# A graph layer with routed experts: start of the first batch and order of the last outputs

## The diff under test

Batch 0's x is loaded by one transfer of 1 MB instead of three parts, its adjacency in two halves. The router's rows and bias come by one broadcast to all partitions, issued behind x of batch 1, and the turning on TensorE with its copies goes. The warm-up ahead of the products has 22 rounds instead of 6. In the third aggregation the score moves behind six products of the last quarter. The last two outputs are no longer copied to SBUF (but for one chunk, which goes to `junk`): statistics and affine read PSUM. The second stage starts with batches 15 and 14, and the rows of x for its first two places are loaded earlier, into the two stage slots. The diff is cut to its core.

```diff
+        order = [B - 1, B - 2] + list(range(B - 2))
+        early = {B - 1: [t_bank[c][:, :] for c in range(C)],
+                 B - 2: [o_bank[c][:, :] for c in range(C - 1)] + [junk[:, :]]}
+
+        def row_slot(p):
+
+            return X0 + p - 2 if p >= 2 else OUT0 + B - 2 + p
...
-            sp.dma_start(router_cols[:, :, :].rearrange("p c e -> p (c e)"), router_w).then_inc(loaded_router, 16)
-            for t, cs in enumerate(parts0):
-                cols = slice(cs.start * H, cs.stop * H)
-                sp.dma_start(slot(x_stage, cs.start, cs.stop - cs.start), x_by4[0, :, cols]).then_inc(loaded_x0[t], 16)
-                sp.dma_start(slot(a_stage, cs.start, cs.stop - cs.start), adj_by4[0, :, cols]).then_inc(loaded_a0[t], 16)
+            sp.dma_start(slot(x_stage), x_by4[0]).then_inc(loaded_x0, 16)
+            for t in range(2):
+                sp.dma_start(slot(a_stage, 2 * t, 2), adj_by4[0, :, t * 2 * H:(t + 1) * 2 * H]).then_inc(loaded_a0[t], 16)
             sp.dma_start(slot(x_stage1), x_by4[1]).then_inc(loaded_x1, 16)
+            sp.dma_start(router_rows[:, :], router.partition_broadcast(P)).then_inc(loaded_router, 16)
             sp.dma_start(slot(a_stage1), adj_by4[1]).then_inc(loaded_a1, 16)
-            sp.dma_start(rb[:, :], router_b.partition_broadcast(P)).then_inc(loaded_bias, 16)
...
+            sp.wait_ge(xlo_done, C * B)
+            sp.wait_ge(xsum_done, B)
+            load_rows(0)
+            sp.wait_ge(alo_done, C * B)
+            load_rows(1)
 
             sp.wait_ge(t_full, C * B)
             sp.wait_ge(loaded_w_last, 16)
-            load_rows(0)
-            load_rows(1)
+            load_rows(2)
+            load_rows(3)
...
-            for c in range(C):
-                chunk_hi(xhi0, x_stage, c, loaded_x0[min(c, 2)], xhi_done)
-                chunk_hi(ahi0, a_stage, c, loaded_a0[min(c, 2)], ahi_done)
-                if c == 1:
-                    spread_router(0)
-            for c in range(1, C):
-                spread_router(c)
+            for c in range(3):
+                chunk_hi(xhi0, x_stage, c, loaded_x0, xhi_done)
+            for c in range(2):
+                chunk_hi(ahi0, a_stage, c, loaded_a0[0], ahi_done)
+            chunk_hi(xhi0, x_stage, 3, loaded_x0, xhi_done)
+            for c in range(2, C):
+                chunk_hi(ahi0, a_stage, c, loaded_a0[1], ahi_done)
...
-            keep(B - 2)
-            keep(B - 1, last=True)
+
+            act.wait_ge(racc_done, E * B)
+            act.wait_ge(o_full, C * (B - 1))
+            nc.scalar.activation(junk[:, :], o_bank[C - 1][:, :], ACT.Copy).then_inc(o_kept, 1)
...
-            for c in range(C):
+            x_chunk_lo(0, 0, xlo0, xhi0, x_stage)
+            x_chunk_lo(0, 1, xlo0, xhi0, x_stage)
+            a_chunk_lo(0, 0, alo0, ahi0, a_stage)
+            a_chunk_lo(0, 1, alo0, ahi0, a_stage)
+            for c in range(2, C):
                 x_chunk_lo(0, c, xlo0, xhi0, x_stage)
                 a_chunk_lo(0, c, alo0, ahi0, a_stage)
...
-                    nc.vector.bn_stats(st6[:, c, :], t_bank[c][:, :] if last else slot(OUT0 + i, c)).then_inc(bn_done, 1)
+                    nc.vector.bn_stats(st6[:, c, :], held[c] if held else slot(OUT0 + i, c)).then_inc(bn_done, 1)
...
-                    nc.vector.tensor_scalar(slot(T0 + j, c), slot(OUT0 + j, c), abb[:, 0, c, j:j + 1],
+                    nc.vector.tensor_scalar(slot(T0 + p, c), early[j][c], abb[:, 0, c, j:j + 1],
...
-                    if h == C - 1 and spare:
-                        pe.wait_ge(o_kept, C)
-                        score(i, o_bank[C - 1])
-                    elif h == C - 1:
+                    if h == C - 1 and not spare:
                         pe.wait_ge(scores_read, i + 1)
                     for m in range(C):
+                        if spare and h == C - 1 and m == 2:
+                            pe.wait_ge(o_kept, C)
+                            score(i, o_bank[C - 1])
...
             pe.wait_ge(const_set, 1)
-            warm_up(6)
-            pe.wait_ge(ident_set, 2)
-            pe.wait_ge(loaded_router, 16)
-            for c in range(C):
-                turn_router(c)
+            warm_up(22)
             aggregate_0()
```

More of the change, by code:

```diff
@@ L24, with build @@
 AX_X = mybir.AxisListType.X
-def build(nc, x, adj_t, w, router_w, router_b, gamma_beta, out):
+def build(nc, x, adj_t, w, router, gamma_beta, out):
     B, N, H = x.shape
@@ L76, in build @@
         x_stage1, a_stage1 = OUT0 + B - 4, OUT0 + B - 3
-        rw = sb("router_w_rows", [P, E, H])
-        rb = sb("router_b_rows", [P, E])
-        router_cols = sb("router_cols", [P, C, E])
+        router_rows = sb("router_rows", [P, E * H + E])
+        rw = router_rows[:, 0:E * H].rearrange("p (e h) -> p e h", e=E)
+        rb = router_rows[:, E * H:]
         gb = sb("gamma_beta", [P, 2, E, C])
@@ L123, in build @@
         scores_ps = t_bank[C - 1]
-        loaded_router, loaded_bias, loaded_bn = sem("loaded_router"), sem("loaded_bias"), sem("loaded_bn")
-        loaded_x0 = [sem(f"loaded_x0_part{t}") for t in range(3)]
-        loaded_a0 = [sem(f"loaded_a0_part{t}") for t in range(3)]
+        loaded_router, loaded_bn = sem("loaded_router"), sem("loaded_bn")
+        loaded_x0 = sem("loaded_x0")
+        loaded_a0 = [sem(f"loaded_a0_half{t}") for t in range(2)]
         loaded_x1, loaded_a1 = sem("loaded_x1"), sem("loaded_a1")
-        router_turned, router_spread = sem("router_turned"), sem("router_spread")
         loaded_x, loaded_a = sem("loaded_x"), sem("loaded_a")
@@ L148, in build @@
         coef_done = sem("coef_done")
-        loaded_row = [sem(f"loaded_row{j}") for j in range(B)]
+        loaded_row = [sem(f"loaded_row{p}") for p in range(B)]
         aff_v, aff_a, aff_p = sem("aff_v"), sem("aff_a"), sem("aff_p")
@@ L196, in _, with load_rows @@
                 load_xa(i)
[L198 to L205, removed]
+            def load_rows(p):
+                sp.dma_start(slot(row_slot(p)), x_by4[order[p]]).then_inc(loaded_row[p], 16)
@@ L208, in _, with store_rows @@
+            def store_rows(p):
+                sp.wait_ge(fin_done, FIN_DVE * (p + 1))
+                sp.wait_ge(fin_a, FIN_ACT * (p + 1))
+                sp.dma_start(out_by4[order[p]], slot(row_slot(p))).then_inc(stored, 16)
+            sp.wait_ge(xlo_done, C * B)
[3 more added lines that the diff above has]
+            load_rows(1)
             sp.wait_ge(t_full, C * B)
             sp.wait_ge(loaded_w_last, 16)
-            load_rows(0)
@@ L211, in _ @@
-            load_rows(1)
+            load_rows(2)
+            load_rows(3)
             sp.wait_ge(o_full, C * (B - 1))
+            load_rows(6)
+            load_rows(7)
+            sp.wait_ge(o_full, C * B)
             load_rows(4)
             load_rows(5)
[L217 to L234, removed]
+            for p in range(2, B - AHEAD):
+                sp.wait_ge(aff_p, C * (p - 1))
+                load_rows(p + AHEAD)
+                store_rows(p - 2)
+            for p in range(B - AHEAD - 2, B - BY_CHUNK):
+                store_rows(p)
@@ L235, in _ @@
+            for p in range(B - BY_CHUNK, B):
                 for c in range(C):
-                    if c < FIN_DVE or j == B - 1:
-                        sp.wait_ge(fin_done, FIN_DVE * j + c + 1)
-                    else:
-                        sp.wait_ge(fin_a, FIN_ACT * j + c - FIN_DVE + 1)
-                    sp.dma_start(out_by4[j, :, c * H:(c + 1) * H], slot(X0 + j, c)).then_inc(stored, 16)
+                    if c < FIN_DVE or p == B - 1:
+                        sp.wait_ge(fin_done, FIN_DVE * p + c + 1)
+                    else:
+                        sp.wait_ge(fin_a, FIN_ACT * p + c - FIN_DVE + 1)
+                    sp.dma_start(out_by4[order[p], :, c * H:(c + 1) * H], slot(row_slot(p), c)).then_inc(stored, 16)
@@ L291, in _ @@
             share = prod[:, 0:E * 2 * C * (B - FIRST)].rearrange("p (e s b) -> p e s b", e=E, s=2 * C)
-            spread = abb[:, :, :, FIRST:].rearrange("p s c b -> p (s c) b")
+            spread = abb[:, :, :, 0:B - FIRST].rearrange("p s c b -> p (s c) b")
             pool.wait_ge(coef_done, 1)
@@ L295, in _ @@
                 share, ab[:, :, :, :].rearrange("p e s c -> p e (s c)").unsqueeze(3).broadcast_to([P, E, 2 * C, B - FIRST]),
-                mask[:, :, FIRST:].unsqueeze(2).broadcast_to([P, E, 2 * C, B - FIRST]), ALU.mult).then_inc(spread_step, 1)
+                mask[:, :, 0:B - FIRST].unsqueeze(2).broadcast_to([P, E, 2 * C, B - FIRST]), ALU.mult).then_inc(spread_step, 1)
             for e in range(1, E):
@@ L300, in _, with affine @@
                                         ALU.add).then_inc(coef_done if e == E - 1 else spread_step, 1)
-            def affine(j):
-                q = j % 2
-                pool.wait_ge(turned, C * (j - 1))
+            def affine(p):
+                q, j = p % 2, order[p]
+                pool.wait_ge(turned, C * (p - 1))
                 for c in range(C):
```

(124 more changed lines are left out.)

1 line of the change is left out of this document (removed).

## The program it belongs to

```python
scores = x.mean(axis=1) @ router_w + router_b
top1 = jnp.argmax(scores, axis=-1)
W = expert_w[top1]
support = jnp.einsum('bnh,bhk->bnk', x, W)
out = jnp.einsum('bnm,bmk->bnk', adj, support)
# mean and var of out over all rows of all batches with the same expert
y = (out - m) * inv * bn_gamma[top1][:, None, :] + bn_beta[top1][:, None, :]
x = _layernorm(x + jax.nn.relu(y), axis=-1)
```

## The kernel as it stood

| quantity | value |
| --- | --- |
| time, median of 3 runs | 445.1 us (444.6 to 446.14) |
| profiled execution | 447.27 us, its span 445.4 us |
| TensorE (PE) busy | 401.1 us, 90% of the span |
| VectorE (DVE) busy | 359.4 us, 81% |
| ScalarE (ACT) busy | 242.2 us, 54% |
| GpSimd (POOL) busy | 127.2 us, 29% |
| chain that ended last | PE 77%, DVE 16%, issue 3%, DMA 1%, ACT 1% |

### Profiler output for the unedited kernel

How to read it: one execution, slowest core, us unless ns; L and a number is a source line. 1 busy time by engine, 2 the same in 40 slices (tenths; PEclk the granted TensorE clock), 3 DMA queues, 4 the chain that set the end, 5 groups by cost and what they waited for, 6 DMA issues and landing times.

```text
span 445.4 us, 6847 instructions
## 1 busy us (share of the span) xinstructions
PE 401.1 (90%) x1896; PEld 335.6 (75%) x1896; DVE 359.4 (81%) x827; ACT 242.2 (54%) x492; POOL 127.2 (29%) x160
## 2 busy tenths in 40 slices
PE   6999999999999999999999999999999996564640
PEld 6887788888888888888888888888888886453640
DVE  1878698687878787787878787878787589999996
ACT  3926254545454545454545454545452527899995
POOL 0040334040404040404040303030300006999960
PEclk9999999999999999999999999999999999989885
DMA  7740644525252524252525242525202859899988
GB/s 192 287 184 1 227 163 177 180 104 188 95 188 94 188 94 188 94 188 94 188 94 188 94 188 94 188 94 188 94 0 94 303 217 351 323 408 425 425 366 295
DMA packets 13837, 84.05 MB, mean 189 GB/s; under 512 B 1921, under 2 KB 1921, under 8 KB 4225
## 3 DMA queue, kind: packets, MB, share of 16 engines
q1 hardware_dynamic: 11520, 67.14, 40.1%
q0 software_dynamic: 2304, 16.78, 10.7%
HBM read 67.14 MB, written 16.78 MB: 188 GB/s over the span
## 4 chain that ended last, share of the span: by engine, by line
PE 77%; DVE 16%; issue 3%; DMA 1%; ACT 1%; SPq 0%; DVEq 0%; POOLq 0%; POOL 0%
PE bank L766 26%; PE bank L767 25%; PE bank L768 25%; DVE arena L729 7%; DVE arena L744 6%; DMA arena<-adj_t_dram 1%; DVE arena L670 1%; DVE alo L502 1%; DVE junk L556 1%; PE bank L773 0%; DVE xlo L502 0%; DVE tlo L541 0%; ACT router_w_rows L473 0%; DVE row_stats L737 0%; ACT arena L450 0%
## 5 line engine op out<-in xcount | busy, mean ns | idle before, releaser
L766 PE MATMUL bank<-ahi,xhi 128*128 128x512 f32 x256 | 101.8, 398 | 2.6 <-DVE alo L502 2.6
L767 PE MATMUL bank<-alo,xhi 128*128 128x512 f32 x256 | 100.4, 392 | 0.0
L768 PE MATMUL bank<-ahi,xlo 128*128 128x512 f32 x256 | 100.3, 392 | 0.0
L766 PE MATMUL bank<-thi,whi 128*128 128x512 f32 x240 | 93.5, 389 | 0.0
L767 PE MATMUL bank<-tlo,whi 128*128 128x512 f32 x240 | 93.4, 389 | 0.0
L768 PE MATMUL bank<-thi,wlo 128*128 128x512 f32 x240 | 93.4, 389 | 0.0
L259 POOL DMA_DIRECT2D arena<-w_dram x16 | 9.2, 578 | 266.4 <-issue 266.4
L379 ACT ACTIVATE thi<-bank 128x512 fp32r<-128x512 f32 x64 | 37.8, 598 | 79.3 <-PE bank L768 78.7
L541 DVE TENSOR_TENSOR tlo<-bank,thi 128x512 fp32r<-128x512 f32 x64 | 43.5, 688 | 29.2 <-ACT thi L379 29.2
L502 DVE TENSOR_TENSOR xlo<-arena,xhi 128x512 fp32r<-128x512 f32 x64 | 42.5, 718 | 30.1 <-ACT xhi L342 22.7
L368 ACT ACTIVATE whi<-arena 128x512 fp32r<-128x512 f32 x60 | 32.9, 620 | 56.6 <-DMA arena<-w_dram 56.6
(11 more groups left out here) (96 smaller groups left out, 543.1 us busy)
## 6 DMA issues: line engine op xcount, KB each, us to landing
arena<-x_dram SPq DMA_DIRECT2D x31, 1024.0 KB, 5.3
arena<-w_dram POOLq DMA_DIRECT2D x16, 1024.0 KB, 5.1
arena<-adj_t_dram SPq DMA_DIRECT2D x15, 1024.0 KB, 4.9
out_dram<-arena SPq DMA_DIRECT2D x13, 1024.0 KB, 8.2
out_dram<-arena SPq DMA_DIRECT2D x12, 256.0 KB, 3.2
arena<-x_dram SPq DMA_DIRECT2D x2, 256.0 KB, 6.2
arena<-adj_t_dram SPq DMA_DIRECT2D x2, 256.0 KB, 7.0
arena<-x_dram SPq DMA_DIRECT2D x1, 512.0 KB, 8.7
```

What stands on the lines that cost most here:

```text
L766: nc.tensor.matmul(dst, shi, mhi, start=start, stop=False)
L767: nc.tensor.matmul(dst, shi, mlo, start=False, stop=False)
L768: return nc.tensor.matmul(dst, slo, mhi, start=False, stop=stop)
```

## Forecast, written ahead of the run

TensorE was taken to set the time up to 364 us, VectorE after it. From 445.1 us, 1.45 us at the start and 0.45 us at the score were subtracted, giving 443.2 us, range 441.4 to 445.4.

## Measured

Change in run time: -0.26%.

The kernel after the change takes 444.31 us (median of 20 runs, 443.25 to 445.5), the kernel before beside it 445.26 us (20 runs, 443.98 to 446.67). The ratio is 0.9974, with a 95% interval of 0.9964 to 0.9985: about 1.2 us less. A later measurement of the same two kernels gave 0.9972 (0.9959 to 0.9985).

What follows compares the result with a forecast made beforehand.

Steps and rivals of the forecast that it cites:

- the longer warm-up would keep the clock: Start: 22 rounds fill TensorE's idle 2.23 us, so the clock loss of 1.7 us in the first products goes.
- 1.45 were forecast: Start: net gain of 1.45 us, from 1.7 us of clock less 0.25 us for the later first product.
- The warm-up was to end near 8.2 us: Start: 44 records, perhaps 7 us, end near 8.2 us; a gap of about 1.3 us follows that the clock should survive.
- 6.3 were assumed: Start: x of batch 0, 1 MB in long packets, lands near 6.3 us, and products wait for all of it.
- the forecast 9.5 us: Start: products begin near 9.5 us, 0.25 us later than before, after x, four casts and a subtraction.
- moving the router's score behind six products removes its wait: Third aggregation: TensorE's 0.36 us wait for the router's sum, about 0.45 us with the restart, goes.
- 1 MB more ahead of the adjacency of batch 1 would cost no wait: Start: the broadcast adds 1 MB behind x of batch 1, wanted only some 6 us later; no wait expected.
- The prediction gave the end a zero: End: nothing won; VectorE runs the same operations without a gap, reading PSUM instead of SBUF.
- the removed copies bring nothing themselves: End: the last statistics begin when the last matmul releases its bank, not when ScalarE's copies are done; no gain.
- earlier loads of rows bring nothing: Second stage: earlier loads take bytes from a stretch where VectorE did not wait for them; no gain.
- Forecast were 1.9 us: Whole kernel: 1.45 us at the start and 0.45 us at the score, taken from 445.1 us to give 443.2 us.
- The chance of 0.6 for faster: Whole kernel: faster 0.6, same 0.29, slower 0.11, with 443.2 us predicted.

Runs made afterwards that it cites:

- The start alone: Kernel before with only the changed loads, casts, warm-up of 22 rounds, late router broadcast and later score: 444.48 us, ratio 0.9954 to the kernel before.
- the end alone: Kernel before with only PSUM operands, second-stage order 15, 14, 0 to 13, earlier row loads and ScalarE's loop unrolled: 444.89 us, ratio 0.9968.

## Review

### Why the prediction was right, and where it was not

**The main cause.** The change gains about 1.2 us (ratio 0.9974, interval 0.9964 to 0.9985) because TensorE's clock no longer falls in the first block of products. With the warm-up cut back from 22 rounds to 6 and nothing else changed, the kernel took 446.44 us, 1.0015 of the kernel before: the whole gain was gone and the affines after the last statistics began 2.0 to 2.1 us later. The products of the first block then came every 0.43 us up to 13.97 us, where with 22 rounds they came every 0.23 us.

**The start.** The prediction said that the longer warm-up would keep the clock, worth 1.7 us, for a first product 0.25 us later. In the traces the granted clock was 1.00 where it had been 0.50 to 0.92, the first block of 48 products took 1.57 us less, the first product came 0.21 us later (9.45 against 9.24 us), and the next block 1.36 us earlier; 1.45 were forecast. The mechanism and the size were right. Two of its inner steps were not. The warm-up was to end near 8.2 us and leave 1.3 us idle; in the four traces with 22 rounds it ended between 8.1 and 9.3 us and left from nothing to 1.3 us, as the 44 matmuls took from 6.8 to 8.1 us. And the first product was bound by the adjacency, whose cast began at 8.04 us, not by x, which was there by 5.79 us where 6.3 were assumed. That the first product stood within 0.05 us of the forecast 9.5 us is therefore partly luck: x came 0.5 us earlier than assumed, and the three casts of x were followed by a wait of 0.58 us for the adjacency.

**The score.** That moving the router's score behind six products removes its wait was right, but the size was not: 0.45 us were forecast, and the next projection began 0.62 us earlier than the first block's gain explains. 0.25 us of this lead was lost again, some 0.02 us with each of the following batches. The prediction had no such term, and its cause stays open.

**The broadcast.** That 1 MB more ahead of the adjacency of batch 1 would cost no wait was right: its first low part stood 1.9 us before its product.

**The end.** The prediction gave the end a zero, since VectorE would do the same operations out of PSUM. In the traces this step failed: the five affines took 3.68 us out of PSUM against 3.39 us out of SBUF (to 0.01 us in all eight traces), 0.29 us on the path. That the removed copies bring nothing themselves was right: the last statistics waited for the last matmul as before. That earlier loads of rows bring nothing is in line with the second stage, which takes 41.6 to 41.7 us without its normalisations in all six kernels with the whole affine. The timed runs do not confirm the 0.29 us: with only the end changed the kernel was 0.8 to 2.0 us faster than the kernel before, which is taken up under what stays open.

**The sum.** Forecast were 1.9 us, measured about 1.2. In the first pair of traces the terms are 1.36 us for the first block, 0.62 for the score, 0.25 lost in the loop and 0.29 lost to PSUM; the first sum with x began 1.45 us earlier. Averaged over traces, the affines begin at 368.47 us with the old start (three traces: 368.64, 368.57, 368.19) and at 366.82 us with the new (four: 366.90, 366.81, 366.76, 366.80): 1.65 us, less than in the first pair because in one trace with the old start the first adjacency was cast 0.4 to 0.5 us earlier than in the other two. Less 0.29 us for PSUM this is 1.36 us, inside both measured intervals (0.7 to 1.6 us and 0.7 to 1.8 us). So 443.2 us was 1.1 us too fast, mostly because the gain was put too high. The chance of 0.6 for faster was given without a bound; the measured gain of 0.26% is clear of noise, but small beside the 2.7 us by which executions of the kernel before differ among themselves.

**The profile pair misleads.** The spans of the two profiles differ by 3.5 us. 1.45 of them lie before the first sum. Another 2.3 us are the normalisations, 27.53 us in the profiled execution of before and 25.21 in that of after, and 0.2 us are lost again after the last of them; with GpSimd's affine cut to 8 of 512 columns the normalisations took 21.8 and 21.9 us in the two kernels. The 2.3 us are how VectorE and GpSimd fell into step in those executions and not an effect of the change that the timed runs confirm.

**What stays open.** With only the start changed the ratio to the kernel before was 0.9954 (0.9940 to 0.9968), with only the end changed 0.9968 (0.9955 to 0.9981). These sum to about 3.5 us (2.5 us by the medians), while both together give 1.2 us. The start alone agrees with its trace, whose affines begin 1.7 us earlier than in the mean of the old start. What does not fit is the end alone: by its trace it should lose 0.3 us outside the normalisations, and by the medians it won 1.0. One may suppose that its timed executions fell into a quicker step of VectorE and GpSimd than its profiled one, which was its slowest, and that the whole change has this less often; single traces can't show it. The two halves were timed on one chip, on which the whole change was not timed, so a difference between chips is not excluded either. Neither was tried further. The cause of the gain rests on the start, and does not need the end.

### What to carry to other kernels

Read the pace of the first products, not only their start: here filling a gap of 2 us in front of them was worth the whole gain, and the rearranged loads without it none. In the traces a result that is read twice is not cheaper out of PSUM: the copy that is saved was off the path, the slower read is on it. Where two engines work on SBUF without waiting for each other, one profile of each kernel can differ by over 2 us; subtract the part that varies before comparing two traces.

### What the runs showed that was not expected

- VectorE's float32 normalisation of a chunk in SBUF takes from 0.53 to 1.08 us, a group of three from 1.45 to 2.6 us, by whether GpSimd's affine (128 x 512) runs beside it. With 128 x 8 there all groups took 1.45 to 1.47 us.
- TensorE kept the pace of 0.23 us a product after idle times of 0.17, 0.93 and 1.30 us ahead of the products, and fell to 0.43 us after 1.83 us (only the end changed), 2.05 us (the kernel before with GpSimd's affine cut to 8 columns), 2.23 us (before) and 4.94 us (22 rounds cut to 6). The idle time is not the only difference: the kernels that kept the pace ran 44 small matmuls before it, the others 28, and the last one 12. With 1.83 us the second to fifth product still came 0.23 to 0.24 us apart, and the slow pace lasted from 10.5 to 13.5 us.
- The granted clock in the windows read 1.00 from 10 to 14 us in the kernel with 6 rounds of warm-up, whose matmuls had the slow pace of 0.43 us. It also read 1.00 over the first 12 matmuls of the warm-up, which took 2.93 us, 0.24 us each, where 44 of them took 5.07 us at the end of the projections. The pace is the surer sign.
- The first transfers in long rows ran at 426 to 434 GB/s from 3 to 5 us in the kernel after; those of the kernel before, in three parts and behind the router's columns, at 119 to 137 GB/s in the same stretch. The first product did not gain from it, since it waits for the adjacency.
